# Expert stages of a routed feed-forward layer: the order of work inside a step, and how its inputs are loaded

## The chip, the core and the metric

The kernel runs on one core of a Trainium2 chip. Five engines with queues of their own work side by side: TensorE (PE, with its weight loads as PEld), VectorE (DVE), ScalarE (ACT), GpSimd (POOL) and SyncE (SP), which here only issues DMAs. The engines wait for each other through semaphores. The metric is the time of one execution on the device in microseconds (us); the lower the better.

## The reference

A mixer, a mixture-of-experts layer, a recurrent layer and the same mixture of experts once more act on 8 x 1024 tokens of 128 numbers, each added to its input. The expert layer, which runs twice, is what the change touches:

```python
score = jax.nn.softmax(xf @ Wg + bg, axis=-1)          # 8192 tokens, 16 experts
gate, idx = jnp.max(score, axis=-1), jnp.argmax(score, axis=-1)
pos = ...                                              # rank of a token within its expert
keep = pos < cap                                       # cap = 512
buf = jnp.zeros((n_exp, cap, d), x.dtype).at[idx, safe_pos].add(jnp.where(keep[:, None], xf, 0.0))
h = jax.nn.relu(jnp.einsum('ecd,edh->ech', buf, W1) + b1[:, None, :])
y = jnp.einsum('ech,ehd->ecd', h, W2) + b2[:, None, :]
out = y[idx, safe_pos] * gate[:, None]                 # then x + out; xf is the layer norm of x
```

## The kernel before

The stages run one after the other, each in a block that ends in a barrier of all engines: mixer with its long convolution, mixer output with the first routing, expert stage 1, recurrent stage with the second routing, expert stage 2. Routing writes each kept token's row (128 values, mean, 1/deviation, gate, token number) into its expert's slots in device memory.

`build_experts` is one expert stage. It holds all 16 x 512 rows in the tile `rows` (named `G` in the code) and takes one expert per step. Weights arrive in single precision (`w1f`, `w2f`, two buffers each) and are split into a high and a low half (`w1h`, `w1l`, `w2h`, `w2l`), as are the columns (`xth`, `xtl`) and the hidden values (`hth`, `htl`); each product is three matmuls, high by high, high by low and low by high. ACT makes the high halves, DVE the low ones.

The order of work is written out by hand, for each engine, in a function `step(e, par)`. Steps 0, 1, 14 and 15 are written out, and steps 2 to 13 are a loop with two steps per pass. In step e:

- PE runs, for k = 0 to 3, `hidden(e, k)` (quarter k of the hidden layer into `pH`, two banks in turn) and `outer(e-1, k)` (what expert e-1's quarter adds to `pY`). After k = 1 it turns the rows of expert e+1 (`transpose_rows`, `pX`), after k = 2 the outputs of expert e-2 (`transpose_out`, `pO`).
- ACT runs `outs(e-2)` (`yt`, from `pY`), then `relus(e, 0)` to `relus(e, 3)`, each of them two activations (`hf` and `hth`). After quarter 1 come `columns(e+1)` (`xth`) and the high half of W1 of expert e+1, after quarter 2 the high half of W2 of expert e.
- DVE runs `low_hidden(e, 0)` to `(e, 3)` (`htl`). After quarter 1 come `low_columns(e+1)` (`xtl`) and the low half of W1 of expert e+1, after quarter 2 the low half of W2 of expert e. At the end stand `norm(e+2)` (`xn`) and `add(e-2)` (a copy of the token numbers, then four `e_o`: output by gate plus input).
- POOL sends the four 128-row pieces of `e_o` to their tokens with indirect DMAs, L1075, and sets buffers free with `rows_free` (L1068), which `add` two experts later waits for.
- SP loads the rows of experts 0 and 1, the first four weight tiles, the rows of the other 14 experts, and then in a loop the weights, each when its buffer is free. In stage 1 it loads the recurrent stage's weights behind these; ACT and DVE split them at the end of the stage (L988, L993).

PE's first product of a step waits for the low halves of both of its inputs:

```python
def hidden(e, par, k):
    if k == 0:
        pe.wait_ge(x_low, e + 2)
        pe.wait_ge(w1_low, e + 1)
    pe.wait_ge(h_high, HC * e + k + 1)
```

## Time and profile before

| what | value |
|---|---|
| time, median of 3 runs | 1394.77 us (1392.09 to 1397.13) |
| span of the profiled execution | 1399.5 us |
| PE busy in the span | 1009.2 us, 72% |
| DVE busy in the span | 1012.7 us, 72% |
| ACT busy in the span | 687.6 us, 49% |
| POOL busy in the span | 484.9 us, 35% |
| DMA e_rows<-slots, 2 issues of 3696 KB, median to landing | 15.3 us |
| DMA e_w1f and e_w2f, 32 issues each of 256 KB, median to landing | 3.1 and 2.8 us |

The profiled execution's only own time is its span; what lies around the span isn't given for it. Its span is 0.3% above the median of the three runs. The shares are means over five stages with different limits. The two expert stages take about 145 us and 135 us of the span, from 479 us to 625 us and from 1256 us to 1393 us, and there PE and ACT are busy nearly all the time, so the page's shares say little about them. A row of the timeline gives the start, the duration, the engine, the line, the output and inputs, and in brackets how long the engine stood idle before it and what ended that. Instructions of one engine overlap a little: the distance from start to start is what one costs in a full queue.

### The profile page before, as it was taken

What the parts mean: (1) busy time and instruction counts of PE and PEld (TensorE: products, weight loads), DVE (VectorE), ACT (ScalarE), POOL (GpSimd) and SP (SyncE); (2) the same over time, 40 slices, a digit from 0 to 9 for tenths busy, and PEclk for the clock granted to TensorE, in tenths of its full rate; (3) what the DMA queues carried; (4) which work ended last, traced back from release to release, by engine and by line L of the source; (5) the groups of instructions that cost most, each with busy time, mean ns of one, the idle gap of its engine ahead of it and who ended that gap; (6) DMA issues with size and microseconds to landing.
All of it is one profiled execution on the core that took longest, in us unless ns stands there. A gap on an engine that the chain in (4) does not pass through costs nothing. (4 is left out here: it accounts for less than half of the span.)

```text
span 1399.5 us, 21591 instructions
## 1 busy us (share of the span) xinstructions
PE 1009.2 (72%) x6313; PEld 791.6 (57%) x6313; DVE 1012.7 (72%) x2822; ACT 687.6 (49%) x1125; POOL 484.9 (35%) x379
## 2 busy tenths in 40 slices
PE   4445436664665199916999999999999999707993
PEld 1123216564565177714877777777777777605772
DVE  5988967554997289834677777888777776637993
ACT  3366541003332099924555555555555555208993
POOL 0364460002566327770112222222222222320776
PEclk9676657776665599967999999999999999858997
DMA  2176908983331343411001100000000000015330
GB/s 67 38 143 125 194 0 154 198 144 94 92 91 58 106 148 104 163 35 46 8 16 31 31 24 22 20 27 26 26 26 26 27 19 19 20 47 187 100 96 31
DMA packets 121393, 98.88 MB, mean 71 GB/s; under 512 B 8385, under 2 KB 108558, under 8 KB 121352
## 3 DMA queue, kind: packets, MB, share of 16 engines
q1 hardware_dynamic: 112220, 85.96, 25.3%
q0 software_dynamic: 8192, 11.90, 2.7%
q10 hardware_dynamic: 940, 0.54, 0.1%
q8 instruction: 18, 0.29, 0.1%
q14 instruction: 23, 0.19, 0.0%
HBM read 69.05 MB, written 34.47 MB: 74 GB/s over the span
## 5 line engine op out<-in xcount | busy, mean ns | idle before, releaser
L1398 POOL TENSOR_TENSOR b_sf<-b_h,b_sk 128x512 f32<-128x512 f32 x64 | 82.4, 1287 | 405.4 <-DVE b_h L1621 384.1
L1413 PE MATMUL b_pZ<-b_xih,b_Wz_high 128*128 128x512 f32 x256 | 101.9, 398 | 11.2 <-DVE b_xil L1595 11.2
L1075 POOL DMA_INDIRECT x<-e_o,e_token x64 | 85.4, 1334 | 67.1 <-DVE e_o L1221 46.8
L1599 DVE TENSOR_TENSOR b_sl<-b_sf,b_sh 128x512 fp32r<-128x512 f32 x64 | 43.9, 686 | 83.3 <-ACT b_sh L1522 81.9
L1413 PE MATMUL b_pH<-b_xih,b_Wh_high 128*128 128x512 f32 x256 | 103.7, 405 | 0.4
L1413 PE MATMUL b_pZ<-b_xih,b_Wz_low 128*128 128x512 f32 x256 | 100.4, 392 | 0.0
L1413 PE MATMUL b_pZ<-b_xil,b_Wz_high 128*128 128x512 f32 x256 | 100.3, 392 | 0.0
L947 PE MATMUL pY<-VG,toep 128*128 128x64 f16 (+4 forms) x1920 | 68.3, 202 | 44.0 <-DVE VG L932 36.5
L1413 PE MATMUL b_pH<-b_xih,b_Wh_low 128*128 128x512 f32 x256 | 99.8, 390 | 0.0
L1413 PE MATMUL b_pH<-b_xil,b_Wh_high 128*128 128x512 f32 x256 | 99.8, 390 | 0.0
L1212 DVE TENSOR_TENSOR e_htl<-e_hf,e_hth 128x512 fp32r<-128x512 f32 x128 | 85.9, 689 | 18.5 <-ACT e_hth L1161 18.3
L1075 POOL DMA_INDIRECT out<-e_o,e_token x64 | 75.2, 1175 | 68.0 <-DVE e_o L1221 52.4
L1535 ACT ACTIVATE b_z<-b_pZ,b_bz 128x512 f32<-128x512 f32 x64 | 44.0, 688 | 107.0 <-PE b_pZ L1413 107.0
L1160 ACT ACTIVATE e_hf<-e_pH,cols 128x512 f32<-128x512 f32 x128 | 92.2, 721 | 5.9 <-PE e_pH L1090 5.7
L308 POOL DMA_INDIRECT slots<-b_rows,r_idx x64 | 70.3, 1099 | 66.6 <-DVE r_idx L294 51.9
L1161 ACT ACTIVATE e_hth<-e_pH,cols 128x512 fp32r<-128x512 f32 x128 | 92.7, 724 | 0.0
L947 PEld LDWEIGHTS pY<-VG,toep 128*128 128x128 f16 x1920 | 66.8, 109 | 45.7 <-DVE VG L932 24.0
L308 POOL DMA_INDIRECT slots<-o_rows,r_idx x64 | 62.9, 982 | 49.8 <-DVE r_idx L294 30.5
L1522 ACT ACTIVATE b_sh<-b_sf 128x512 fp32r<-128x512 f32 x64 | 40.1, 626 | 68.3 <-POOL b_sf L1398 68.3
L1198 DVE TENSOR_SCALAR e_xn<-e_rows 128x128 f32 (+1 forms) x128 | 37.3, 365 | 43.0 <-DMA e_rows<-slots 42.9
L1515 ACT ACTIVATE b_sk<-b_pU,cols 128x512 f32<-128x512 f32 x64 | 43.8, 685 | 44.4 <-PE b_pU L1413 44.4
L662 PE MATMUL pP<-X0T,Y 128*128 128x512 f32 x96 | 57.9, 762 | 10.7 <-ACT X0T L730 5.2
(241 smaller groups left out, 3002.3 us busy)
## 6 DMA issues: line engine op xcount, KB each, us to landing
toep<-filt_rows SPq DMA_DIRECT2D x16, 1408.0 KB, 16.7
slots<-empty SPq DMA_DIRECT2D x2, 4224.0 KB, 34.4
e_w1f<-in_L_ffn_W SPq DMA_DIRECT2D x32, 256.0 KB, 3.1
e_w2f<-in_L_ffn_W SPq DMA_DIRECT2D x32, 256.0 KB, 2.8
e_rows<-slots SPq DMA_DIRECT2D x2, 3696.0 KB, 15.3
U<-in_L_attn_a_u SPq DMA_DIRECT2D x8, 512.0 KB, 4.1
o_u<-in_L_attn_a_u SPq DMA_DIRECT2D x8, 512.0 KB, 5.0
x<-o_rows SPq DMA_DIRECT2D x8, 512.0 KB, 3.7
```

The lines of the kernel that those rows point to most:

```text
L308: pool.indirect_dma_start(out=self.slots, out_offset=bass.IndirectOffsetOnAxis(ap=self.idx[:, par, j:j + 1], axis=0), in_=self.R[:, par, j ...
L662: last = pe.matmul(pP[g][:, FREE * h:FREE * h + FREE], w_in[:, g * D:g * D + D], XNT[:, FREE * h:FREE * h + FREE], start=True, stop=True)
L947: last = pe.matmul(pY[r][:, c, B * d:], toep[:, r, c, k, x0 - P * d:x0 - P * d + P], VG[:, r, v, c, 0:B * (TB - d)], start=d == 0 and (k, ...
L1075: pool.indirect_dma_start(out=out, out_offset=bass.IndirectOffsetOnAxis(ap=token[:, par, j:j + 1], axis=0), in_=O[:, par, j, :], in_offset ...
L1160: act.activation(HF[:, k, :], pH[k % 2][:], ACT.Relu, bias=bias)
L1161: act.activation(HT[0][:, par, k, :], pH[k % 2][:], ACT.Relu, bias=bias).then_inc(h_high, 1)
L1212: nc.vector.tensor_tensor(HT[1][:, par, k, :], HF[:, k, :], f32(HT[0][:, par, k, :]), ALU.subtract).then_inc(h_low, 1)
L1398: pool.tensor_tensor(SF[:, m, :], H[:, par, m, :], SK[:, par, m, :], ALU.add).then_inc(s_done, 1)
L1413: last = pe.matmul(dst, w[i], x[j], start=start and n == 0, stop=stop and n == len(PARTS) - 1)
L1515: act.activation(dst, pU[q][:], ACT.Silu, bias=cols[:, bias:bias + 1]).then_inc(up_read, 1)
L1535: act.activation(Z[:, m, :], pZ[:], ACT.Tanh, scale=0.5, bias=bz2[:, m:m + 1]).then_inc(z_read, 1)
L1599: nc.vector.tensor_tensor(S[1][:, m, :], SF[:, m, :], f32(S[0][:, m, :]), ALU.subtract).then_inc(sl, 1)
```

## The change

It touches `build_experts` in four places, and the semaphores of an earlier stage.

- The rows are loaded by SP in four pieces, experts 0, 1, 2 to 3 and 4 to 15, each with its own semaphore, ahead of all weights. DVE waits for piece 0 before `norm(0)`, piece 1 before `norm(1)`, piece 2 at the end of step 0 and piece 3 at the end of each even step of the loop.
- The first four weight tiles are issued from ACT's queue at the start of the stage, no longer from SP's.
- In a step of ACT and of DVE the half of W2 of expert e moves ahead, behind quarter 0, and the half of W1 of expert e+1 moves back, behind quarter 2. On DVE `add(e-2)` moves from the end of the step to behind quarter 1.
- PE's `transpose_out(e-2)` moves from behind k = 2 to behind k = 1, ahead of `transpose_rows(e+1)`.
- The semaphores of the mixer's first part are allocated without a context, and cleared and freed at the start of the mixer's output stage. The clear is one instruction on POOL.

```diff
@@ build_mixer_out
+        nc.clear_and_free_semaphores(keep["used"])
@@ build_experts
+        PIECES = ((0, 1), (1, 2), (2, 4), (4, NE))
+        rows_landed = [sem(f"rows_landed{n}") for n in range(len(PIECES))]
...
-            sp.dma_start(G[:, 0:2], rows[:, 0:2]).then_inc(first_rows, 16)
-            for par in range(2):
-                sp.dma_start(W1F[:, par], w1[par]).then_inc(w1_landed[par], 16)
-                sp.dma_start(W2F[:, par], w2[par]).then_inc(w2_landed[par], 16)
-            sp.dma_start(G[:, 2:NE], rows[:, 2:NE]).then_inc(other_rows, 16)
+            for landed, (a, b) in zip(rows_landed, PIECES):
+                sp.dma_start(G[:, a:b], rows[:, a:b]).then_inc(landed, 16)
...
-                    if k == 2 and exists(e - 2):
+                    if k == 1 and exists(e - 2):
                         transpose_out(e - 2, par)
...
+            for par in range(2):
+                act.dma_start(W1F[:, par], w1[par]).then_inc(w1_landed[par], 16)
+                act.dma_start(W2F[:, par], w2[par]).then_inc(w2_landed[par], 16)
@@ step of ACT
                 relus(e, par, 0)
+                weights(e, par, w2_landed, W2F, W2, w2_high)
                 relus(e, par, 1)
                 if exists(e + 1):
                     columns(e + 1, 1 - par)
+                relus(e, par, 2)
+                if exists(e + 1):
                     weights(e + 1, 1 - par, w1_landed, W1F, W1, w1_high)
-                relus(e, par, 2)
-                weights(e, par, w2_landed, W2F, W2, w2_high)
                 relus(e, par, 3)
@@ step of DVE
                 low_hidden(e, par, 0)
+                low_weights(e, par, W2F, W2, w2_high, w2_low)
                 low_hidden(e, par, 1)
+                if exists(e - 2):
+                    add(e - 2, par)
                 if exists(e + 1):
                     low_columns(e + 1, 1 - par)
+                low_hidden(e, par, 2)
+                if exists(e + 1):
                     low_weights(e + 1, 1 - par, W1F, W1, w1_high, w1_low)
-                low_hidden(e, par, 2)
-                low_weights(e, par, W2F, W2, w2_high, w2_low)
                 low_hidden(e, par, 3)
                 if exists(e + 2):
-                    if isinstance(e, int) and e == 0:
-                        dve.wait_ge(other_rows, 16)
+                    if isinstance(e, int):
+                        if e == 0:
+                            dve.wait_ge(rows_landed[2], 16)
+                    elif par == 0:
+                        dve.wait_ge(rows_landed[3], 16)
                     norm(e + 2)
-                if exists(e - 2):
-                    add(e - 2, par)
-
-            dve.wait_ge(first_rows, 16)
+
+            dve.wait_ge(rows_landed[0], 16)
             norm(0)
             low_weights(0, 0, W1F, W1, w1_high, w1_low)
             low_columns(0, 0)
+            dve.wait_ge(rows_landed[1], 16)
             norm(1)
```

DVE in step 14 of stage 2, which is written out and has the order of every step; before (in a row: line, operation, output and inputs, shape, and the semaphores waited for):

```order
L1212 TENSOR_TENSOR e_htl<-e_hf,e_hth 128x512 [waits e2_h_high] x2
L1204 TENSOR_TENSOR e_xtl<-e_pX,e_xth 128x512 [waits e2_x_high]
L1208 TENSOR_TENSOR e_w1l<-e_w1f,e_w1h 128x512 [waits e2_w1_high]
L1212 TENSOR_TENSOR e_htl<-e_hf,e_hth 128x512 [waits e2_h_high]
L1208 TENSOR_TENSOR e_w2l<-e_w2f,e_w2h 128x512 [waits e2_w2_high]
L1212 TENSOR_TENSOR e_htl<-e_hf,e_hth 128x512 [waits e2_h_high]
L1218 COPY e_token<-e_rows 128x4 [waits e2_rows_free,e2_o_ps]
L1221 SCALAR_TENSOR_TENSOR e_o<-e_pO,e_rows 128x128 x4
```

DVE at the same place, after (the second of the last two e_htl belongs to step 15):

```order
L1221 TENSOR_TENSOR e_htl<-e_hf,e_hth 128x512 [waits e2_h_high]
L1217 TENSOR_TENSOR e_w2l<-e_w2f,e_w2h 128x512 [waits e2_w2_high]
L1221 TENSOR_TENSOR e_htl<-e_hf,e_hth 128x512 [waits e2_h_high]
L1227 COPY e_token<-e_rows 128x4 [waits e2_rows_free,e2_o_ps]
L1230 SCALAR_TENSOR_TENSOR e_o<-e_pO,e_rows 128x128 x4
L1213 TENSOR_TENSOR e_xtl<-e_pX,e_xth 128x512 [waits e2_x_high]
L1221 TENSOR_TENSOR e_htl<-e_hf,e_hth 128x512 [waits e2_h_high]
L1217 TENSOR_TENSOR e_w1l<-e_w1f,e_w1h 128x512 [waits e2_w1_high]
L1221 TENSOR_TENSOR e_htl<-e_hf,e_hth 128x512 [waits e2_h_high] x2
```

The five instructions of `add` now stand ahead of the low halves of the next expert's columns and of its W1, and W1's has also changed places with the third `htl`.

ACT in the same step 14, before:

```order
L1165 ACTIVATE e_yt<-e_pY,cols 128x512 [waits e2_y_ps]
L1160 ACTIVATE e_hf<-e_pH,cols 128x512 [waits e2_h_low,e2_h_ps]
L1161 ACTIVATE e_hth<-e_pH,cols 128x512
L1160 ACTIVATE e_hf<-e_pH,cols 128x512 [waits e2_h_low,e2_h_ps]
L1161 ACTIVATE e_hth<-e_pH,cols 128x512
L1150 ACTIVATE e_xth<-e_pX 128x512 [waits e2_xt_ps]
L1154 ACTIVATE e_w1h<-e_w1f 128x512 [waits e2_w1_1]
L1160 ACTIVATE e_hf<-e_pH,cols 128x512 [waits e2_h_low,e2_h_ps]
L1161 ACTIVATE e_hth<-e_pH,cols 128x512
L1154 ACTIVATE e_w2h<-e_w2f 128x512 [waits e2_w2_0]
L1160 ACTIVATE e_hf<-e_pH,cols 128x512 [waits e2_h_low,e2_h_ps]
L1161 ACTIVATE e_hth<-e_pH,cols 128x512
```

ACT at the same place, after:

```order
L1173 ACTIVATE e_yt<-e_pY,cols 128x512 [waits e2_y_ps]
L1168 ACTIVATE e_hf<-e_pH,cols 128x512 [waits e2_h_low,e2_h_ps]
L1169 ACTIVATE e_hth<-e_pH,cols 128x512
L1162 ACTIVATE e_w2h<-e_w2f 128x512 [waits e2_w2_0]
L1168 ACTIVATE e_hf<-e_pH,cols 128x512 [waits e2_h_low,e2_h_ps]
L1169 ACTIVATE e_hth<-e_pH,cols 128x512
L1158 ACTIVATE e_xth<-e_pX 128x512 [waits e2_xt_ps]
L1168 ACTIVATE e_hf<-e_pH,cols 128x512 [waits e2_h_low,e2_h_ps]
L1169 ACTIVATE e_hth<-e_pH,cols 128x512
L1162 ACTIVATE e_w1h<-e_w1f 128x512 [waits e2_w1_1]
L1168 ACTIVATE e_hf<-e_pH,cols 128x512 [waits e2_h_low,e2_h_ps]
L1169 ACTIVATE e_hth<-e_pH,cols 128x512
```

The high half of W2 now stands between the first two quarters, and that of the next W1 behind the third.

## Rows read from the trace of the kernel before

**Rows 1.** Busy time per engine in three stretches: start:end, length, engines, granted clock, DMA, GB/s

```profile
502.01:590.33 88.32, 87.08 (x416) 67.04 (x416) 83.87 (x203) 87.99 (x158) 59.07 (x46) 1.00 0.36 113
1280.14:1368.10 87.96, 87.01 (x417) 67.17 (x417) 83.50 (x203) 87.95 (x157) 56.23 (x46) 1.00 0.30 91
1272.00:1277.00 5.00, 3.15 (x16) 2.36 (x15) 2.82 (x8) 2.82 (x6) 0.00 (x0) 1.00 0.50 167
```

**Rows 2.** Timeline of ACT in a loop step of stage 2: start, duration, instruction, idle before

```profile
1334.29 0.73 ACT L1165 ACTIVATE e_yt<-e_pY,cols 128x512 f32<-128x512 f32 x1
1334.86 0.74 ACT L1160 ACTIVATE e_hf<-e_pH,cols 128x512 f32<-128x512 f32 x1
...
1336.10 0.69 ACT L1160 ACTIVATE e_hf<-e_pH,cols 128x512 f32<-128x512 f32 x1
...
1337.73 0.64 ACT L1154 ACTIVATE e_w1h<-e_w1f 128x512 fp32r<-128x512 f32 x1
1338.25 0.70 ACT L1160 ACTIVATE e_hf<-e_pH,cols 128x512 f32<-128x512 f32 x1
...
1347.29 0.72 ACT L1161 ACTIVATE e_hth<-e_pH,cols 128x512 fp32r<-128x512 f32 x1
```

**Rows 3.** Timeline of DVE in the same steps

```profile
1340.31 0.68 DVE L1208 TENSOR_TENSOR e_w2l<-e_w2f,e_w2h 128x512 fp32r<-128x512 f32 x1
...
1341.84 1.11 DVE L1198 TENSOR_SCALAR e_xn<-e_rows 128x128 f32 x4
1342.87 0.16 DVE L1218 COPY e_token<-e_rows 128x4 int32 x1
...
1343.97 1.28 DVE L1212 TENSOR_TENSOR e_htl<-e_hf,e_hth 128x512 fp32r<-128x512 f32 x2
1345.17 0.69 DVE L1204 TENSOR_TENSOR e_xtl<-e_pX,e_xth 128x512 fp32r<-128x512 f32 x1
...
1346.37 0.68 DVE L1212 TENSOR_TENSOR e_htl<-e_hf,e_hth 128x512 fp32r<-128x512 f32 x1
...
1348.04 0.69 DVE L1212 TENSOR_TENSOR e_htl<-e_hf,e_hth 128x512 fp32r<-128x512 f32 x1 [0.38 <-ACT e_hth L1161]
```

**Rows 4.** Timeline of PE in the same steps

```profile
1335.57 0.39 PE L1090 MATMUL e_pH<-e_xth,e_w1l 128*128 128x512 f32 x1
...
1341.12 0.49 PE L1090 MATMUL e_pY<-e_hth,e_w2h 128*128 128x512 f32 x1
...
1341.68 0.40 PE L1090 MATMUL e_pY<-e_hth,e_w2l 128*128 128x512 f32 x1
```

**Rows 5.** Timeline of the start of stage 2, all engines

```profile
1256.16 0.37 SPq L1043 DMA_DIRECT2D e_rows<-slots  x1
1256.57 0.46 SPq L1045 DMA_DIRECT2D e_w1f<-in_L_ffn_W  x1
...
1259.97 1.11 DVE L1198 TENSOR_SCALAR e_xn<-e_rows 128x128 f32<-128x128 f32 x4 [16.20 <-DMA e_rows<-slots]
1260.85 0.63 ACT L1154 ACTIVATE e_w1h<-e_w1f 128x512 fp32r<-128x512 f32 x1 [21.02 <-DMA e_w1f<-in_L_ffn_W]
...
1274.47 1.12 DVE L1198 TENSOR_SCALAR e_xn<-e_rows 128x128 f32<-128x128 f32 x4 [2.00 <-DMA e_rows<-slots]
```

**Rows 6.** Timeline of DVE at the start of stage 1

```profile
496.33 1.12 DVE L1198 TENSOR_SCALAR e_xn<-e_rows 128x128 f32<-128x128 f32 x4 [0.83 <-DMA e_rows<-slots]
```

**Rows 7.** Timeline of POOL at the end of stage 2

```profile
1365.22 1.27 POOL L1075 DMA_INDIRECT out<-e_o,e_token  x1 [1.73 <-DVE e_o L1221]
...
1391.60 0.98 POOL L1075 DMA_INDIRECT out<-e_o,e_token  x1 [0.31 <-issue]
```

**Rows 8.** Timeline of POOL and DVE at the end of stage 1

```profile
611.20 1.28 DVE L993 TENSOR_TENSOR b_W_low<-b_W_raw,b_W_high 128x512 fp32r<-128x512 f32 x2
611.63 6.71 POOL L1075 DMA_INDIRECT x<-e_o,e_token  x1 [0.30 <-DVE e_o L1221]
...
623.78 0.98 POOL L1075 DMA_INDIRECT x<-e_o,e_token  x1 [0.30 <-issue]
```

More of the change, by code:

```diff
@@ L516, in build_mixer, with sem1 @@
             ps1 = lambda n, s: c1.enter_context(nc.psum_tensor(n, s, F32))
-            sem1 = lambda n: c1.enter_context(nc.semaphore(n))
+            keep["used"] = []
+            def sem1(n):
+                keep["used"].append(nc.alloc_semaphore(name=n))
+                return keep["used"][-1]
             fscale = sb1("fscale", [P, 4])
@@ L1011, in build_experts @@
         pX, pH, pY, pO = ps("pX"), *([ps(f"{n}{r}") for r in range(2)] for n in ("pH", "pY", "pO"))
-        (first_rows, other_rows, xn_ready, xt_ps, x_high, x_low, w1_high, w1_low, w2_high, w2_low, h_ps, h_high, h_low,
+        (xn_ready, xt_ps, x_high, x_low, w1_high, w1_low, w2_high, w2_low, h_ps, h_high, h_low,
          y_ps, y_ready, o_ps, o_ready, rows_free) = (sem(x) for x in (
-             "first_rows other_rows xn_ready xt_ps x_high x_low w1_high w1_low w2_high w2_low h_ps h_high h_low "
+             "xn_ready xt_ps x_high x_low w1_high w1_low w2_high w2_low h_ps h_high h_low "
              "y_ps y_ready o_ps o_ready rows_free").split())
         sent = [sem("sent0"), sem("sent1")]
+        PIECES = ((0, 1), (1, 2), (2, 4), (4, NE))
+        rows_landed = [sem(f"rows_landed{n}") for n in range(len(PIECES))]
         w1_landed, w2_landed = ([sem(x + "0"), sem(x + "1")] for x in ("w1_", "w2_"))
```

## The prediction

> **What bounds the kernel now.** I read the two expert stages alone, first by the table of stretches, then by the timelines of single engines, with the chain of waits only to see that it ends on POOL's last send. The two stretches of [rows 1] run from the first `yt` of a stage to its fourteenth, 13 steps each: 88.32 and 87.96 us, so 6.79 and 6.77 us a step. ACT is busy for 87.99 and 87.95 us of them. ACT sets the step; PE (87 us, pipelined) and DVE (84 us) have a little to spare, and the granted clock is 1.00. So no step can be much shorter, and what a new order can win lies at the start and the end of a stage. What it can lose is a step that is no longer set by the sum of ACT's work but by a ring of engines that wait for each other in turn.
>
> At the start, DVE's first `xn` begins 3.81 us after SP's first issue, and later DVE stands idle for the other rows: 2.00 us in stage 2, 0.83 us in stage 1 [rows 5, 6]. At the end POOL is last. In stage 2 it sends without a gap from 1365.22 to 1392.58, twenty sends [rows 7], 24.48 us after the fourteenth `yt` (1368.10). In stage 1 one send takes 6.71 us while DVE splits the recurrent weights, and five more follow until 624.76 [rows 8], 34.43 us after 590.33.
>
> **The change part by part.**
>
> *The order inside a step* is the largest term. Before, `xl` and W1's low half of expert e+1 follow quarter 1 at once, and PE has both long before it begins expert e+1. Now `add` stands ahead of them, and W1's low half also waits for the third quarter. PE's `hidden(e+1, 0)` needs W1's low half, ACT's first two quarters need PE, DVE's second quarter needs ACT, and behind it the same instructions stand again. That is a ring. Its length, with distances from start to start where a queue is full:
>
> - DVE: `htl` of quarter 1, 0.60 (two in 1.20, 1343.97 to 1345.17); `add`, 1.10 (1342.87 to 1343.97); `xtl` and `htl` of quarter 2, 0.60 each (the same kind of instruction; 1345.17 to 1346.37 holds two); the low half of W1, 0.68 to its end (as the one of W2 at 1340.31) [rows 3]. Sum 3.58.
> - DVE to PE: the low half at 1340.31 ends at 1340.99 and PE starts at 1341.12, 0.13. Three matmuls from that start to the end of the third, 1341.12 to 1342.08, 0.96 [rows 3, 4].
> - PE to ACT: the third matmul at 1335.57 ends at 1335.96 and ACT's `hf` starts at 1336.10, 0.14 [rows 2, 4].
> - ACT: `hf`, `hth` (0.57 each, 1334.29 to 1334.86 for one), the high half of W2 (0.52, 1337.73 to 1338.25), `hf` (0.57), `hth` to its end (0.72) [rows 2]. Sum 2.95.
> - ACT to DVE: 1348.01 to 1348.04, 0.03 [rows 2, 3].
>
> Together 3.58 + 1.09 + 0.14 + 2.95 + 0.03 = 7.79 us. ACT does the rest of its step (columns, third quarter, W1, fourth quarter, `yt`) between the second quarter and the next first one, and would stand idle for some 1.0 us a step, as would PE. Nothing of the ring can run ahead: every queue is in order, and the wait for W1's low half stands ahead of the product. Only DVE's `htl` of quarter 3 and `xn` are outside, 0.60 + 1.03 (1341.84 to 1342.87, [rows 3]), and fit in DVE's wait for the next quarter 0. Thirteen steps come to 101.3 us in place of 88.3 and 88.0: **+13.0 and +13.3**. Where the hand-overs cost 0.03 as ACT to DVE does, the ring is 7.58 and the loss 2.7 less a stage. With 0.1 more for registers that a loop sets ahead of `add` it is 7.89 and the loss 1.3 more. I take 7.79, since each hand-over has its own row.
>
> *The move of the output's turning* costs PE nothing: the same four matmuls, and quarter 2 starts a little later than before, where ACT's third quarter has about 1 us to spare in the ring. `add` does not wait for it: it stands behind quarter 1.
>
> *SP's waits.* SP's loop issues W1's load when its low half is done, now later in a step, and W2's now earlier. Each buffer is wanted a whole step after it is free, and a load lands in about 3 us (the table's 3.1 and 2.8), so nothing waits; without that cover a step would gain 3 us. In stage 1 the loads of the recurrent weights follow W2's last load and come at about the same place of a step.
>
> *Rows in pieces, and weights from ACT.* DVE's idle 0.83 and 2.00 us for rows go. Late next is expert 1: its W1 low half now stands behind `w2l` and the third `htl`, 1.2 us later than before, and PE's step 1 with it. Stage 1 gains 0 to 0.8, I take 0.4. Stage 2 gains 1.2 more, 1.6. The first piece is half as large, and the first W1 is issued beside it in place of 0.41 us behind it. It landed 4.28 us after its issue [rows 5], though `columns(0)` needs it only after `xn` and a turn. Between +0.5 (the weights' bytes now run against the rows) and -0.7 I take **-0.4** a stage, nearer to the gain since the first piece has half the bytes. The Trainium skill ("Trainium Kernel Development and Optimization", Key Constraints) says that DMAs from SP, ACT and POOL share the same 16 DMA engines and that issuing from several engines saves only the issue time. By that alone this term would be 0, and the total 0.8 higher; no run so far shows it. ACT's four issues (0.37 to 0.46 each on SP) end some 2 us into the stage, before ACT has anything to do at 1260.85; with no such cover they would cost 2 us a stage.
>
> *The tail of stage 2.* In the ring, ACT runs `xth`, two activations, `w1h` and two more, some 3.4 us, between the end of quarter 1 and `yt`, so `yt` stands about 4.4 us ahead of DVE's next quarter 1. So `add(13)` ends 4.4 + 0.6 + 1.2 = 6.2 us after the fourteenth `yt`. POOL, with 7.79 us for four sends of 1.29 (0.98 and 0.31 idle, [rows 7]), has no backlog any more. Twelve sends take 15.5, and I add 0.5 for sends that DVE stretches: 22.2 in place of 24.5, **-2.3** (between -3.4 and -1).
>
> *The tail of stage 1.* `add(15)` still waits until POOL's second send of expert 14 lets expert 13's buffer go: 6.2 + 6 x 1.29 = 13.9. With `add`, the split begins 15.0 after the fourteenth `yt`, in place of 20.9 (611.20, [rows 8]). One send is held 6.7, four follow in place of five: 15.0 + 0.4 + 6.7 + 5.2 = 27.3, -7.1. Loads of the recurrent weights may hold sends just before that, by up to 3; I take **-6.5**.
>
> *The clear of semaphores.* One instruction on POOL, which no row shows; nearest is a single queue instruction of 0.37 [rows 5]. Between 0 and 0.4 I take 0, since POOL is not what the mixer's output waits for first.
>
> Sum: stage 1, 13.0 - 0.4 - 0.4 - 6.5 = +5.7; stage 2, 13.3 - 1.6 - 0.4 - 2.3 = +9.0. Together **+14.7**. The profiled execution would go from a span of 1399.5 to about 1414. Put on the median of the runs, which is 0.3% lower, it is 1394.8 + 14.7 = 1409.5. I go a little below that, to **1408.5**, since the first of the thirteen steps holds the first `add` and is not yet a full turn of the ring.
>
> **The rivals.**
>
> *The ring does not bind, faster.* If W1's low half were ready before PE asks for it, ACT's 6.77 would stay. Then the starts give 1.2 to 2.0, `add` comes some 3.4 us earlier in each step, and POOL's gapless tail starts that much earlier: about -3.5 in stage 1 and -4.6 in stage 2, 1386.7. It decides at a ring shorter than 6.77, so the sum would have to be 1.0 too long. Against it: each term has a row. For it: the terms come from a busy queue and might overlap in a way that distances do not show. Chance 0.08.
>
> *The ring binds, and more of it is given back.* Ring of 7.4 to 7.5, starts and tails at their better ends: +13.0 + 13.3 - 2 x 13 x 0.3 = 18.5, less 14 of starts and tails: +4, some 1399, within or just outside of 0.3%. Chance 0.12, of which 0.10 within.
>
> *The clock falls.* With 1 us idle in each 7.79, PE might be granted 1.2 GHz in part of the stages. Then PE's 6.69 us a step (87.0 over 13) would double to 13.4 and set the step. A tenth of 26 steps so would add 14 us, 1423. Against it: in a stretch of 5 us in which PE was busy 3.15, the clock stayed at 1.00 [rows 1]. Chance 0.05.
>
> **How the numbers follow.** The forecast has 0.75, the others 0.08, 0.12 and 0.05. About 0.3% is what a measurement of this kernel can tell from no change, 1390.6 to 1399.0. So faster 0.08, same 0.10, slower 0.82. The forecast's own range is 1401 to 1416, from a ring of 7.6 with better tails to one of 7.9 with weaker ones. To 1396 it takes in most of the smaller loss, and leaves out the faster case and the clock.
>
> **What would show it.** The distance between two `yt` inside a stage: 7.7 to 7.9 if the ring holds, 6.8 if not. PE idle for about 1 us ahead of `e_pH`, with DVE's `w1l` as what ended it, and ACT idle ahead of `hf` with PE's `e_pH`. DVE's waits for rows gone. POOL idle between experts, and the end of stage 2 about 22 us after the fourteenth `yt`. The prediction is wrong if a step stays below 7.2, or if POOL still sends without a gap in the last four experts.

## The result, and the profile after

The changed kernel takes 1414.84 us (median of 4 runs, 1413.82 to 1415.82), the kernel before 1394.99 us (4 runs): a ratio of 1.0145 with a 95% interval of 1.0127 to 1.0163, 19.9 us slower. The prediction said 1408.5, between 1396 and 1416.

The stretches between a stage's first and fourteenth `yt`, of the kernel after (columns as in [rows 1]):

```profile
502.14:603.87 101.73, 86.20 (x416) 68.28 (x416) 85.82 (x208) 90.67 (x157) 59.24 (x49) 1.00 0.37 114
1281.08:1383.51 102.43, 86.15 (x416) 68.28 (x416) 85.68 (x208) 90.52 (x157) 59.52 (x49) 1.00 0.27 78
```

Thirteen steps take 101.73 and 102.43 us in place of the 88.32 and 87.96 of [rows 1], with nearly the same work: PE 86, DVE 86, ACT 91 (before 87, 84 and 88). ACT filled the stretch before; now no engine does, and each is idle for 11 us or more. The granted clock is 1.00 in both.

What the engines wait for in the loop, 1290 to 1365 us (engine, line, releaser: us in total, times, longest):

```profile
POOL out L1080 <- DVE e_o L1230: 19.6, 9, 2.7
...
DVE e_htl L1221 <- ACT e_hth L1169: 12.9, 20, 1.0
PE e_pH L1095 <- DVE e_w1l L1217: 10.1, 8, 1.4
ACT e_hf L1168 <- PE e_pH L1095: 9.2, 15, 1.2
```

The lower three are one circle: DVE waits for ACT, ACT for PE, PE for DVE. One turn of it, first on DVE, from the second quarter's `htl` (1340.83) to the next one (1348.70):

```profile
1340.83 0.69 DVE L1221 TENSOR_TENSOR e_htl<-e_hf,e_hth 128x512 fp32r<-128x512 f32 x1 [0.38 <-ACT e_hth L1169]
1341.44 0.16 DVE L1227 COPY e_token<-e_rows 128x4 int32 x1
1341.51 1.12 DVE L1230 SCALAR_TENSOR_TENSOR e_o<-e_pO,e_rows 128x128 f32<-128x128 f32 x4
1342.54 0.68 DVE L1213 TENSOR_TENSOR e_xtl<-e_pX,e_xth 128x512 fp32r<-128x512 f32 x1
1343.14 0.68 DVE L1221 TENSOR_TENSOR e_htl<-e_hf,e_hth 128x512 fp32r<-128x512 f32 x1
1343.74 0.68 DVE L1217 TENSOR_TENSOR e_w1l<-e_w1f,e_w1h 128x512 fp32r<-128x512 f32 x1
...
1347.03 0.69 DVE L1221 TENSOR_TENSOR e_htl<-e_hf,e_hth 128x512 fp32r<-128x512 f32 x1 [0.86 <-ACT e_hth L1169]
...
1348.70 0.69 DVE L1221 TENSOR_TENSOR e_htl<-e_hf,e_hth 128x512 fp32r<-128x512 f32 x1 [0.38 <-ACT e_hth L1169]
```

Then the same turn on PE and on ACT:

```profile
1344.55 0.49 PE L1095 MATMUL e_pH<-e_xth,e_w1h 128*128 128x512 f32 x1 [1.15 <-DVE e_w1l L1217]
...
1345.11 0.39 PE L1095 MATMUL e_pH<-e_xth,e_w1l 128*128 128x512 f32 x1
...
1352.53 0.49 PE L1095 MATMUL e_pH<-e_xth,e_w1h 128*128 128x512 f32 x1 [1.36 <-DVE e_w1l L1217]
```

```profile
1345.73 0.69 ACT L1168 ACTIVATE e_hf<-e_pH,cols 128x512 f32<-128x512 f32 x1 [0.73 <-PE e_pH L1095]
...
1347.97 0.70 ACT L1169 ACTIVATE e_hth<-e_pH,cols 128x512 fp32r<-128x512 f32 x1
```

From 1340.83: DVE 0.61 + 1.10 + 0.60 + 0.60 + 0.68 to 1344.42 (the shown distances from start to start, the last to its end), 0.13 to PE at 1344.55, three matmuls 0.95 to 1345.50, 0.23 to ACT at 1345.73, five activations 2.94, and 0.03 to DVE at 1348.70. That is 7.87 us, the step.

### The profile page after: what moved, and what is told of

Same layout as the page of the kernel before. It is cut to its first block and busy times, and to the rows that moved or that the text cites. A ratio compares the mean times of both kernels' runs of the same rounds, so it can differ in the third digit from the quotient of the medians.

```text
span 1412.2 us, 21599 instructions
## 1 busy us (share of the span) xinstructions
PE 1007.4 (71%) x6313; PEld 796.4 (56%) x6313; DVE 1014.0 (72%) x2822; ACT 692.4 (49%) x1125; POOL 479.6 (34%) x379
## 5 line engine op out<-in xcount | busy, mean ns | idle before, releaser
L1080 POOL DMA_INDIRECT x<-e_o,e_token x64 | 79.0, 1235 | 76.4 <-DVE e_o L1230 61.5
L1168 ACT ACTIVATE e_hf<-e_pH,cols 128x512 f32<-128x512 f32 x128 | 88.4, 690 | 31.0 <-PE e_pH L1095 30.1
L1169 ACT ACTIVATE e_hth<-e_pH,cols 128x512 fp32r<-128x512 f32 x128 | 88.4, 690 | 0.0
L1095 PE MATMUL e_pH<-e_xth,e_w1h 128*128 128x512 f32 x128 | 57.6, 450 | 40.8 <-DVE e_w1l L1217 26.2
```

The source lines that it names most:

```text
L1080: pool.indirect_dma_start(out=out, out_offset=bass.IndirectOffsetOnAxis(ap=token[:, par, j:j + 1], axis=0), in_=O[:, par, j, :], in_offset ...
L1095: last = pe.matmul(dst, w[i], x[j], start=start and n == 0, stop=stop and n == len(PARTS) - 1)
L1168: act.activation(HF[:, k, :], pH[k % 2][:], ACT.Relu, bias=bias)
L1169: act.activation(HT[0][:, par, k, :], pH[k % 2][:], ACT.Relu, bias=bias).then_inc(h_high, 1)
```

## The experiments

The theory: a step is set by the ring of the prediction. Its rivals: the new loads cost (rows and weights from two queues); the earlier turning of the outputs costs; of the two moves inside the step, `add` and the weights, one alone is the cause; DVE's sum of work sets the step. A step below is a tenth of the ten from the third to the thirteenth `yt`, in stage 1 and stage 2. A start is from SP's first issue to the first `yt`, a tail from the fourteenth `yt` to the end of POOL's last send. Stage 1 is counted from SP's first issue in it to SP's first issue for the recurrent stage, stage 2 to the end of the span.

**The kernel before, once more** (no edit).

> The kernel before, profiled once more, to learn what its usual execution looks like. In the profiled execution that the prediction was made from, the span is 1399.5 us, while the runs of the kernel take 1392 to 1397 with what lies around the span in them. If that execution was a slow one, the new span is 1390 to 1395, and the stages that are shorter are those in which the measured +19.9 us and the +12.7 of the two spans differ. The first expert stage is the first suspect: it lost only 3.0 us (152.5 to 155.5), where the sum gave 5.7; by this theory it is some 3 us shorter here, in its tail, where one send took 6.71 us. The rival: the span is 1399 again, and the 7 us lie outside of the span or between the runs.

The median of ten runs is 1396.56 us. The profiled one took 1396.48, with a span of 1394.5, 5.0 us less than in the profiled execution of before. Stage 1 is 3.7 shorter (148.78 for 152.52), stage 2 some 1.3 (142.1 for 143.3, both rounded). The reason in stage 1 is what happens to POOL's sends while DVE splits the recurrent weights. [rows 8] had one send of 6.71 us. The same place in the new execution:

```profile
610.21 1.10 POOL L1075 DMA_INDIRECT x<-e_o,e_token  x1 [0.30 <-DVE e_o L1221]
611.62 3.10 POOL L1075 DMA_INDIRECT x<-e_o,e_token  x1 [0.30 <-issue]
615.02 1.90 POOL L1075 DMA_INDIRECT x<-e_o,e_token  x1 [0.30 <-issue]
...
619.79 0.98 POOL L1075 DMA_INDIRECT x<-e_o,e_token  x1 [0.30 <-issue]
```

Same kernel, and the tail is 30.89 us (589.88 to 620.77) in place of 34.43. In stage 2, DVE's wait for the other rows is 0.74 us in place of the 2.00 of [rows 5]:

```profile
1269.44 1.11 DVE L1198 TENSOR_SCALAR e_xn<-e_rows 128x128 f32<-128x128 f32 x4 [0.74 <-DMA e_rows<-slots]
```

So the profiled execution of before was a long one, and this one is what the kernel after is to be compared with. Of the 7.2 us between the two differences (19.9 and 12.7), 5.0 lie in the span of that one execution; the rival that all of them lie outside of it falls.

**The new starts alone.** The order inside a step put back on ACT, DVE and PE:

```diff
-                    if k == 1 and exists(e - 2):
+                    if k == 2 and exists(e - 2):
                         transpose_out(e - 2, par)
@@ step of ACT
-                weights(e, par, w2_landed, W2F, W2, w2_high)
                 relus(e, par, 1)
                 if exists(e + 1):
                     columns(e + 1, 1 - par)
+                    weights(e + 1, 1 - par, w1_landed, W1F, W1, w1_high)
                 relus(e, par, 2)
-                if exists(e + 1):
-                    weights(e + 1, 1 - par, w1_landed, W1F, W1, w1_high)
+                weights(e, par, w2_landed, W2F, W2, w2_high)
@@ step of DVE: the low halves likewise, add(e - 2, par) at the end again
```

> The kernel after with the order of work inside a step put back (ACT, DVE and PE's turning of the outputs); rows in four pieces, weights from ACT's queue and the clear of semaphores stay. The ring theory: a step is 6.75 to 6.80 us again, the starts give 0.5 to 2 us a stage, and the time is 1 to 4 us below that of the kernel before. The rival that the new loads are what costs (rows and weights side by side on queues that share the DMA engines, so that something in the first steps comes late): 5 to 20 us above the kernel before, with the loss in the first two steps of a stage.

1392.15 us, ratio 0.9972 (0.9957 to 0.9988): 3.7 us faster than before. A step is 6.83 and 6.79 us, as in the kernel before. Against the new execution of before, the starts are 21.03 and 20.97 us in place of 22.63 and 22.70. The loads cost nothing; that rival falls.

**The new order alone.** Rows and first weights loaded as before, all else as after:

```diff
-            for landed, (a, b) in zip(rows_landed, PIECES):
-                sp.dma_start(G[:, a:b], rows[:, a:b]).then_inc(landed, 16)
+            sp.dma_start(G[:, 0:2], rows[:, 0:2]).then_inc(first_rows, 16)
+            for par in range(2):
+                sp.dma_start(W1F[:, par], w1[par]).then_inc(w1_landed[par], 16)
+                sp.dma_start(W2F[:, par], w2[par]).then_inc(w2_landed[par], 16)
+            sp.dma_start(G[:, 2:NE], rows[:, 2:NE]).then_inc(other_rows, 16)
```

> The kernel before with the new order of work inside a step (ACT, DVE and PE) and the clear of semaphores, but rows and first weights loaded as before. The ring theory: a step of 7.75 to 7.95 us, ACT idle ahead of a step's first quarter with PE as releaser, PE idle ahead of it with the low half of W1 as releaser; the time is 1 to 4 us above that of the kernel after, 1416 to 1419. The rival that the loads cost: 6.8 us a step and 1395 or less.

1415.82 us, ratio 1.0139 (1.0122 to 1.0157), a step of 7.85 us in both stages. The whole loss is the order's. This execution had a long send in its stage 1:

```profile
617.40 6.72 POOL L1081 DMA_INDIRECT x<-e_o,e_token  x1 [0.31 <-DVE e_o L1228]
...
629.55 0.98 POOL L1081 DMA_INDIRECT x<-e_o,e_token  x1 [0.30 <-issue]
```

Its tail is 27.55 us (602.98 to 630.53). That of the kernel after, whose sends at that place take 1.16, 3.10 and 1.90, is 25.07.

**`add` back at the end of the step**, the weights where the change put them:

```diff
                 low_hidden(e, par, 1)
-                if exists(e - 2):
-                    add(e - 2, par)
...
                     norm(e + 2)
+                if exists(e - 2):
+                    add(e - 2, par)
```

> The kernel after with the sum into the output put back to the end of DVE's step; the weights' halves stay where the change put them. The ring of the prediction loses 1.10 us, but a longer one remains, in which W1's low half waits for W1's high half, which stands behind the third quarter on ACT: 0.68 + 1.09 + 0.14 + ACT's hf, hth, w2h, hf, hth, xth, hf, hth, w1h 5.15 + 0.03 = 7.1 us, and up to 7.4 where PE's third quarter comes late. The ring theory: a step of 7.1 to 7.4 us, so the sum alone is worth 0.4 to 0.8 us of it and the place of W1 the rest. The rival that the sum in mid-step is the whole cause: 6.8 us.

1411.23 us, ratio 1.0108 (1.0076 to 1.0140), a step of 7.51 us. The rival that `add` is the whole cause falls. The ring is longer than I put it by 0.1 to 0.4, and by another way: W1's low half does not wait for its high half but for the third quarter's `htl` ahead of it on DVE.

```profile
1345.45 0.69 DVE L1221 TENSOR_TENSOR e_htl<-e_hf,e_hth 128x512 fp32r<-128x512 f32 x1 [0.46 <-ACT e_hth L1169]
1346.06 0.69 DVE L1217 TENSOR_TENSOR e_w1l<-e_w1f,e_w1h 128x512 fp32r<-128x512 f32 x1
...
1353.01 0.69 DVE L1221 TENSOR_TENSOR e_htl<-e_hf,e_hth 128x512 fp32r<-128x512 f32 x1 [0.67 <-ACT e_hth L1169]
1353.62 0.68 DVE L1217 TENSOR_TENSOR e_w1l<-e_w1f,e_w1h 128x512 fp32r<-128x512 f32 x1
```

**The weights back at their places**, `add` in mid-step ahead of columns and W1 (ACT's step as in the starts-only kernel):

```diff
                 low_hidden(e, par, 0)
-                low_weights(e, par, W2F, W2, w2_high, w2_low)
                 low_hidden(e, par, 1)
                 if exists(e - 2):
                     add(e - 2, par)
                 if exists(e + 1):
                     low_columns(e + 1, 1 - par)
+                    low_weights(e + 1, 1 - par, W1F, W1, w1_high, w1_low)
                 low_hidden(e, par, 2)
-                if exists(e + 1):
-                    low_weights(e + 1, 1 - par, W1F, W1, w1_high, w1_low)
+                low_weights(e, par, W2F, W2, w2_high, w2_low)
                 low_hidden(e, par, 3)
```

> The kernel after with the halves of the weights put back to their places on ACT and DVE (W1 behind the columns, W2 behind the third quarter), the sum still in mid-step ahead of the columns and W1. By rows, ring of W1: DVE 0.60 + 1.10 + 0.60 + 0.68, PE 1.09, ACT 0.14 + 2.43 (no W2 between the quarters), 0.03, together 6.7 us, so this ring alone does not bind. A second chain may: everything behind the sum on DVE waits for the turned outputs, and so for PE's first two quarters. The ring theory: between 6.8 and 7.5 us a step. The rival that the place of the weights is the whole cause: 6.8. The rival that the sum is the whole cause: 7.8.

1399.50 us, ratio 1.0026 (1.0014 to 1.0039), a step of 7.41 and 7.42 us. So either move alone costs 0.6 to 0.7 us a step, and together they cost 1.0 to 1.1. The second chain isn't the one I named. It runs through W2, whose low half stands on DVE behind `add`, `xtl`, `w1l` and the third quarter's `htl`:

```profile
1344.71 0.69 DVE L1220 TENSOR_TENSOR e_htl<-e_hf,e_hth 128x512 fp32r<-128x512 f32 x1 [0.83 <-ACT e_hth L1169]
...
1348.23 0.69 DVE L1216 TENSOR_TENSOR e_w2l<-e_w2f,e_w2h 128x512 fp32r<-128x512 f32 x1
...
1352.14 0.69 DVE L1220 TENSOR_TENSOR e_htl<-e_hf,e_hth 128x512 fp32r<-128x512 f32 x1 [0.86 <-ACT e_hth L1169]
```

```profile
1349.06 0.49 PE L1095 MATMUL e_pY<-e_hth,e_w2h 128*128 128x512 f32 x1 [0.26 <-DVE e_w2l L1216]
...
1349.86 0.40 PE L1095 MATMUL e_pH<-e_xth,e_w1h 128*128 128x512 f32 x1
```

PE's `outer(e, 0)` waits for W2's low half, `hidden(e+1, 1)` stands behind it, ACT's second quarter needs that, and DVE's second `htl` needs ACT: 1344.71 to 1352.14, 7.43 us.

**0.60 us more inside the ring, and outside of it.** The same instruction at two places, into a tile that nobody reads (k == 1, then k == 3):

```diff
                 dve.wait_ge(h_high, HC * e + k + 3)
+                if k == 1:
+                    nc.vector.tensor_tensor(idle[:], HF[:, k, :], f32(HT[0][:, par, k, :]), ALU.subtract)
```

> The kernel after with one more instruction of DVE in each step, a copy of the second quarter's low half into a tile that nobody reads, directly ahead of the second quarter's own one, 0.60 us each. It stands inside of the ring. The ring theory: a step grows by 0.60, from 7.85 to 8.45 us (13 steps of about 109.6 us). The rival that DVE, busy for less than the step, has room for it, and that something else sets the step: 7.85.

> The same instruction of 0.60 us, directly ahead of the fourth quarter's low half, outside of the ring and ahead of the place where DVE stands idle for 0.86 to 0.95 us a step. The ring theory: the step stays at 7.85 to 7.9 us and DVE's idle time there falls to some 0.3. The rival that DVE's sum of work sets the step: 8.45.

One run each. Inside: 1437.49 us, a step of 8.52 and 8.55 us. Outside: 1415.68 us, a step of 7.85 and 7.90 us, as in the kernel after, and DVE's idle time ahead of the first quarter goes from 0.86 to 0.26:

```profile
1348.15 0.69 DVE L1223 TENSOR_TENSOR e_htl<-e_hf,e_hth 128x512 fp32r<-128x512 f32 x1 [0.26 <-ACT e_hth L1169]
```

What a step costs hangs on where an instruction stands, not on DVE's sum of work. Three of the 26 steps with the instruction inside took 10.0 to 10.1 us; the last section has them.

**The outputs turned late again**, all else as after:

```diff
-                    if k == 1 and exists(e - 2):
+                    if k == 2 and exists(e - 2):
                         transpose_out(e - 2, par)
```

> The kernel after with one line put back: PE turns the outputs behind the third quarter instead of the second, as in the kernel before. The rival that the earlier turning keeps PE from the products that the others wait for: the step gets shorter, 7.5 us or less. The ring theory: the sum into the output, in the middle of DVE's step, now waits for PE's third quarter and the turning behind it, with the whole ring behind it on DVE's queue; a step grows to 8.3 to 8.7 us, 13 steps to 108 to 113 us, and DVE's sum shows PE's turning as what it waited for.

1470.97 us (one run), a step of 10.17 and 10.14. The direction is the ring's, and DVE's sum waits for the turning as said, but the step is 1.5 us above the range. In nearly every step PE, idle for longer, is granted a lower clock behind its idle time. DVE and PE in one step:

```profile
1346.42 0.17 DVE L1227 COPY e_token<-e_rows 128x4 int32 x1 [1.01 <-PE e_pO L1126]
```

```profile
1339.42 0.79 PE L1095 MATMUL e_pH<-e_xth,e_w1h 128*128 128x512 f32 x1 [2.10 <-DVE e_w1l L1217]
1340.01 0.63 PE L1095 MATMUL e_pH<-e_xtl,e_w1h 128*128 128x512 f32 x1
```

And two stretches of the same step, then one whole step of stage 1, columns as in [rows 1]:

```profile
1339.40:1343.00 3.60, 3.58 (x9) 2.86 (x10) 1.94 (x6) 1.78 (x3) 2.68 (x4) 0.54 0.37 87
1343.00:1346.00 3.00, 3.00 (x20) 2.46 (x18) 1.48 (x3) 2.50 (x5) 0.28 (x1) 1.00 0.31 89
560.07:568.75 8.68, 6.68 (x32) 5.21 (x32) 6.74 (x17) 6.87 (x13) 4.16 (x4) 1.00 0.21 68
```

After 2.10 us of idle time PE has a granted clock of 0.54 for 3.6 us, mostly the lower of its two levels (1.2 GHz), then 1.00 (2.4 GHz) again. The first product takes 1.77 us until ACT starts (1339.42 to 1341.19) in place of 1.18. The last row is the only one of stage 1's ten steps in which the clock stayed at 1.00. It took 8.68 us, and the only such step of stage 2 took 8.67, at the upper end of the 8.3 to 8.7 that the ring gave; so what lies above the range goes with the clock.

**W1 ahead of `add`.** From the kernel after:

```diff
@@ step of ACT
                     columns(e + 1, 1 - par)
-                relus(e, par, 2)
-                if exists(e + 1):
                     weights(e + 1, 1 - par, w1_landed, W1F, W1, w1_high)
+                relus(e, par, 2)
@@ step of DVE
                 low_hidden(e, par, 1)
-                if exists(e - 2):
-                    add(e - 2, par)
                 if exists(e + 1):
                     low_columns(e + 1, 1 - par)
-                low_hidden(e, par, 2)
-                if exists(e + 1):
                     low_weights(e + 1, 1 - par, W1F, W1, w1_high, w1_low)
+                if exists(e - 2):
+                    add(e - 2, par)
+                low_hidden(e, par, 2)
```

> The kernel after with one thing changed in a step: the high half of the next expert's W1 stands behind the columns on ACT again, its low half stands behind the low half of the columns on DVE, and the sum into the output comes behind that instead of ahead of it. The ring is then, by the same rows: DVE 0.60 + 0.60 + 0.68, PE 1.09, ACT 0.14 + 2.95, 0.03, together 6.1 us, below ACT's own 6.75. The ring theory: a step of 6.65 to 6.8 us, no idle time of ACT ahead of the first quarter; the outputs still come in mid-step, so POOL has no backlog and the tails stay short: 4 to 6 us a stage below the kernel before, 1382 to 1388. The rival that the sum in mid-step costs by itself, because it waits for the turning of the outputs with everything behind it on DVE's queue: 7.3 us a step or more, and 1400 to 1410.

1384.27 us, ratio 0.9914 (0.9900 to 0.9927): 11.6 us faster than the kernel before and the best version here. Some 3.7 of that the new starts give alone (1392.15).

```profile
500.18:587.35 87.17, 85.86 (x416) 67.98 (x415) 82.46 (x205) 87.17 (x157) 59.86 (x46) 1.00 0.41 124
1265.23:1352.38 87.15, 85.99 (x416) 67.96 (x415) 82.88 (x207) 87.15 (x157) 61.39 (x48) 1.00 0.31 90
```

ACT is busy for the whole of both stretches; a step is 6.71 us. Against the new execution of before, a stage's thirteen steps are 1.2 and 0.9 us shorter (87.17 and 87.15), its start 1.7 and 1.9, its tail 3.5 and 1.8. `add` in mid-step is no loss here, where nothing of the next expert's first product stands behind it. Against the kernel after, `add` stands two instructions later.

**W1 at the very front.** Both halves of the next W1 first in a step, `add` behind the first quarter (of DVE's step the new places are shown, the old ones left out):

```diff
@@ step of DVE
+                if exists(e + 1):
+                    low_weights(e + 1, 1 - par, W1F, W1, w1_high, w1_low)
                 low_hidden(e, par, 0)
+                if exists(e - 2):
+                    add(e - 2, par)
+                if exists(e + 1):
+                    low_columns(e + 1, 1 - par)
                 low_weights(e, par, W2F, W2, w2_high, w2_low)
...
+                    norm(e + 2)
                 low_hidden(e, par, 1)
                 low_hidden(e, par, 2)
                 low_hidden(e, par, 3)
```

> The kernel after in another order that keeps the ring short: the halves of the next expert's W1 at the very front of a step on ACT and DVE, the sum behind the first quarter, then columns, W2 and the norm of the rows, and the last three quarters. No product of PE waits for anything that was made later than half a step before. The ring theory: a step of 6.65 to 6.75 us, set by ACT; since the sum comes still earlier in a step, the tails are 0.5 to 2 us a stage shorter than in the version with W1 ahead of the sum (1384.3): 1380 to 1384. The rival that something else then binds, since the sum waits on DVE's queue for the turned outputs with everything behind it: 7.3 us a step, 1398.

1409.57 us, ratio 1.0106 (1.0081 to 1.0131): a miss. Against the version with W1 ahead of `add`, the two stages' steps lose 14.1 us, the starts 6.7 and the tails 3.9. Ten of a stage's thirteen steps take 6.6 to 6.8 us as expected, the other three 8.2 to 10.1. What I had left out for the steps is POOL, which must let go the buffer that `add` writes; all six long steps hold such a wait. DVE, POOL and PE in stage 2:

```profile
1336.62 0.17 DVE L1227 COPY e_token<-e_rows 128x4 int32 x1 [2.24 <-POOLq L1073]
```

```profile
1331.77 3.47 POOL L1080 DMA_INDIRECT out<-e_o,e_token  x1 [0.31 <-issue]
```

```profile
1338.73 0.49 PE L1095 MATMUL e_pH<-e_xth,e_w1h 128*128 128x512 f32 x1 [2.06 <-DVE e_xtl L1213]
```

In this order five instructions with two inputs each (three `htl`, `w1l`, `htl`) follow `norm` without a gap, and one of the four sends of most experts takes 2.6 to 3.7 us (1.9 in the version with W1 ahead of `add`). POOL falls behind, `add` waits for it with the whole ring on its queue, PE is idle for 2.06 us, and its granted clock is 0.54 from 1340.0 to 1343.6. That POOL is the cause is read from these rows; no run took it away. In the starts it is another wait, read in the same way: ACT's high half of the third expert's W1, now at the front of a step, waits for its load, 3.16 us here and 3.10 in stage 1.

```profile
1275.70 0.63 ACT L1162 ACTIVATE e_w1h<-e_w1f 128x512 fp32r<-128x512 f32 x1 [3.16 <-DMA e_w1f<-in_L_ffn_W]
```

**DVE's split of the recurrent weights behind POOL's last send**, in the version with W1 ahead of `add`:

```diff
             experts(pool, step)
+            pool.sem_inc(all_sent, 1)
...
+                dve.wait_ge(all_sent, 1)
                 ahead.split_low(dve)
```

> The version with W1 ahead of the sum (1384.3), and DVE splits the recurrent stage's weights only when POOL has issued the last send of the stage. In that version one send of stage 1 takes 1.16, one 3.10 and one 1.90 us while DVE splits, in place of 0.98 each. From POOL's last send to the first issue of the next stage 6.9 us pass, and the split takes 6.3. If DVE's split is what stretches the sends, all of them take 0.98 here and the last one ends 3.2 us earlier against the fourteenth yt. If the end of the stage then waits only for what is last, the time is 1381 to 1382; if the stage's end needs some us behind DVE's last instruction as it does behind POOL's, the gain is eaten and the time is 1384 to 1387. The rival that the sends are stretched by their own transfers or by the other DMAs: they stay at 3.10 and 1.90.

1384.38 us, ratio 0.9921 (0.9894 to 0.9948), which can't be told from the version without it. POOL's queue counts ahead of its sends: DVE began when two of them were still to come.

```profile
608.92 1.29 DVE L999 TENSOR_TENSOR b_W_low<-b_W_raw,b_W_high 128x512 fp32r<-128x512 f32 x2 [4.92 <-POOLq L1088]
```

```profile
608.13 0.98 POOL L1080 DMA_INDIRECT x<-e_o,e_token  x1 [0.30 <-DMA x<-e_o,e_token]
609.42 1.05 POOL L1080 DMA_INDIRECT x<-e_o,e_token  x1 [0.30 <-issue]
610.77 3.10 POOL L1080 DMA_INDIRECT x<-e_o,e_token  x1 [0.30 <-issue]
```

The sends that were long in the version without it now run ahead of the split and take 0.98; the one of 3.10 us is another send, beside the split. So the split is what holds them, and the rival falls. Other than expected, one of them still meets it: the tail is 26.10 us in place of 27.44, 1.3 less and not 3.2.

## Why the prediction was right or wrong

The prediction came out right: slower, by way of the ring, and near the upper end of its range, 6.3 us above the 1408.5. Term by term, the kernel after against the new execution of before:

| term | stage 1: said, measured | stage 2: said, measured |
|---|---|---|
| start, to the first `yt` | -0.8, -0.8 (22.63 to 21.80) | -2.0, -0.9 (22.70 to 21.78) |
| thirteen steps | +13.0, +13.4 (88.38 to 101.73) | +13.3, +14.4 (88.03 to 102.43) |
| tail, to the end of POOL's last send | -6.5, -5.8 (30.89 to 25.07) | -2.3, -2.6 (24.45 to 21.84) |
| stage | +5.7, +6.7 (148.8 to 155.5) | +9.0, +10.8 (142.1 to 152.9) |

Outside of the stages there are +1.5 (mixer) and -1.3 (recurrent stage). Together that is 17.7, the difference of the two spans (1394.5 and 1412.2), where the sum said 14.7.

**The ring: right.** Between the third and the thirteenth `yt` of both stages, two `yt` are 7.76 to 7.99 us apart. PE is idle for 1.14 to 1.38 ahead of the first product, mostly with `w1l` as releaser, ACT for 0.63 to 0.85. In the turn shown above all terms held within 0.01 but one hand-over, 0.09 longer. In stage 1 every second turn is 7.79 or 7.80 us, as in the sum; in the turns between, the hand-over from DVE to PE is 0.23 to 0.27 in place of 0.13. In stage 2 that one is longer in every second turn too, and in the turns between it is the one from PE to ACT, 0.22 or 0.23 in place of 0.14. The turn behind the one shown, with 0.23 and 0.14:

```profile
1353.09 0.39 PE L1095 MATMUL e_pH<-e_xth,e_w1l 128*128 128x512 f32 x1
```

```profile
1353.62 0.69 ACT L1168 ACTIVATE e_hf<-e_pH,cols 128x512 f32<-128x512 f32 x1 [0.82 <-PE e_pH L1095]
```

That makes a mean step of 7.85 to 7.89 for 7.79, 0.8 to 1.3 us a stage. The prediction had 0.1 more for a loop's registers as a possible addition, at another place (ahead of `add`). A pass of the loop has two steps, and into step 14, which is written out, the two hand-overs take 0.10 and 0.04 and the turn 7.64; but what lengthens them no run shows. The first step, 7.50 and 7.48, is shorter, as said, but the second, at 8.08 and 8.38, is longer.

**The tails: right.** Like has to be set beside like: with short sends stage 1's went from 30.89 to 25.07, with a long one from 34.43 to 27.55 (the new order alone), 5.8 and 6.9 less. The sum's own figure for the latter was 27.3.

**The start of stage 2: too good by 1.1.** The term rested on a wait of 2.00 us for rows [rows 5], which the second execution shows as 0.74. It was an accident of that one execution (the new order alone, with the loads as before, has 0.99), and I had taken it as the kernel's. DVE's waits for rows are gone, as said. The first `xn` begins 3.34 and 3.22 us after SP's first issue, 0.35 and 0.57 earlier than in the second execution of before (3.69 and 3.79); I had said 0.4. The Trainium skill ("Trainium Kernel Development and Optimization", Key Constraints) says that several issuing queues share the same DMA engines and save only the issue time. No run here parts the second queue from the smaller first piece, so this neither contradicts it nor bears it out.

**The base: 2 us.** The profiled execution of before was 5.0 us longer than the second, and the two medians stand 19.9 apart where the spans of single executions stand 17.7. And I took 1.0 off the sum for the first step. With 3.0 from the terms, 1.0 from there and 2.2 between executions, that is nearly the distance of 6.3 from 1408.5 to 1414.8. That the span came out near the sum's (1412.2 for about 1414) is luck: the base was 5.0 too long and the terms 3.0 too small.

**The edits costed at nothing.** The turning of the outputs: right, in the steps of the kernel after `add` never waits for it (behind the last step `add(14)` does, 1.17); put back, it costs 56 us (1470.97 to 1414.84). SP's waits: right, nobody in the loop waits for a weight. The clear: SP's first issue of stage 1 comes between 477.36 and 480.34 us in the eleven kernels that have it, and at 478.87 and 479.13 in those executions of before that don't, so nothing is to be seen of it.

**The rivals.** "The ring does not bind" was put at 1386.7 us. It is not what the change does, but the version with W1 ahead of `add` is that case, 1384.3. "The ring binds, and more of it is given back" was put at some 1399: no turn in the loop is as short as its 7.4 to 7.5, and starts and tails gave back 10.1 in place of 14. "The clock falls" did not come in the steps of the kernel after, but was nearer than 0.05 suggests: 0.60 us more in the ring is enough for it in 3 of 26 steps.

## What to carry to other kernels

Before a step is reordered on engines with queues in order, follow from each instruction that moves the chain through all engines back to itself one step later, and compare its length with the busiest engine's sum of work. What the next step's first product needs goes ahead of work that has time: with two places changed, the kernel with the early `add` was 11.6 us faster than before instead of 19.9 slower. Follow the waits for buffers in the same way, and those in the first steps: the version with W1 at the front has a short ring and lost 25 us to the best one by what it left out. And profile the kernel before twice: one wait of 2.00 us and one send of 6.71 us, which one execution showed, were 0.74 and 3.10 in the next.

## What the runs showed of the hardware

**A send beside DVE's split.** DVE's split has two inputs in SBUF. The same five instructions hold one send of POOL for 6.7 to 6.8 us (before, the new order alone, 0.60 more in the ring) or make three sends take 1.1 to 1.2, 3.1 and 1.9 us (the others, but for the one with the split moved). That is 2.5 to 3.5 us in the tail (25.07 for 27.55, 30.89 for 34.43). In the long case the send started 0.38 to 0.43 us behind the split (before 611.63 and 611.20), in the short one 0.36 to 0.43 (the second of before 610.21 and 609.78), so this distance alone does not decide, and what does stays open. The Trainium skill ("SBUF — State Buffer", Who interferes with whom) says that a DVE instruction with two SBUF inputs contends with a GpSimd instruction that reads SBUF. The run with the split moved agrees: beside it a send took 3.10, ahead of it 0.98. The same section also reports a probe in which `tensor_tensor` did not stall a DMA; these sends are DMAs that POOL issues and it does hold them, so here the measurement decides.

**The granted clock.** In the kernel after, PE was idle for 1.14 to 1.38 us once a step between the third and the thirteenth `yt`, and the clock stayed at 1.00. In the kernel that turns late, it was idle for 1.96 to 2.48, and the clock fell behind 22 of 24 such times. In the one with W1 at the front it fell behind 1.92 to 2.58 and stayed behind 1.58 to 1.88. With 0.60 more in the ring, PE was idle for 1.73 to 1.97 us in most steps, and the clock fell in 3 steps of 26. But one idle time does not decide by its length: in the kernel after, the clock stayed at 1.00 behind 2.05 us in the start of stage 1, and with 0.60 more it fell behind 1.79 us (1312.31) and stayed behind 2.17 (1303.91). What else decides stays open.

```profile
495.07 0.47 PE L1095 MATMUL e_pH<-e_xth,e_w1h 128*128 128x512 f32 x1 [2.05 <-DVE e_w1l L1217]
```

```profile
495.07:498.67 3.60, 3.60 (x18) 3.00 (x19) 3.01 (x7) 2.88 (x6) 0.00 (x0) 1.00 1.06 355
```

One of the 3 steps with 0.60 more, which PE began after 1.88 us of idle time, and the step behind it:

```profile
509.84:519.93 10.09, 8.22 (x32) 6.39 (x32) 7.69 (x19) 7.16 (x14) 6.25 (x5) 0.83 0.25 78
519.93:527.79 7.86, 6.64 (x32) 5.25 (x32) 6.66 (x17) 6.97 (x14) 4.27 (x5) 1.00 0.34 100
```

Most of the others take 8.4 to 8.6 us. A ring that leaves PE idle thus costs at first what it is longer, and then in jumps: some 1.6 us for a step with a fall, of which the step behind it gave back 0.3 to 0.8.
